# Scattering expert tiles straight into the output, each behind the scatter two tiles back

## The diff under test

The two sums and the join are gone. The first stage stores residual plus shared result in `out`, and every scatter adds to `out`. Each waits for the tile two back; where its expert differs from that of the tile before it, it also waits for that neighbour, and otherwise for the tile five back. The peeled tiles always wait for the neighbour. The flags `others` are computed for neighbours. Padding rows have an index above the bound and are dropped by the scatter. The zeroing of `sum_b` and of the spare rows goes too.

```diff
-                    sp.dma_start(sum_a[bass.ds((c - 1) * CHUNK, CHUNK), :].rearrange("(t p) d -> p t d", p=P),
+                    sp.dma_start(out[bass.ds((c - 1) * CHUNK, CHUNK), :].rearrange("(t p) d -> p t d", p=P),
                                  x1[:, :, :]).then_inc(acc_out, 16)
...
-                if turn.front:
-                    sp.dma_start(sum_b[bass.ds(c * CHUNK, CHUNK), :].rearrange("(t p) d -> p t d", p=P),
-                                 padrow[:, 0:D].unsqueeze(1).to_broadcast([P, TT, D])).then_inc(zero_out, 16)
...
-            for i in range(JOIN):
-                for n, s in enumerate(sums):
-                    sp.dma_start(part[:, n, i, :], s[0:TOKENS, :].rearrange("(p i n) d -> i p (n d)", p=P, i=JOIN)[i]
-                                 ).then_inc(part_in[i], 16)
-            sp.wait_ge(o_out, 16 * JOIN)
+            sp.wait_ge(acc_out, 16 * CHUNKS)
...
-            for i in range(JOIN):
-                act.wait_ge(summed, i + 1)
-                act.dma_start(out.rearrange("(p i n) d -> i p (n d)", p=P, i=JOIN)[i], part[:, 0, i, :]).then_inc(o_out, 16)
...
-                note(V.memset(other[:, 0:4], 1.0))
-                note(V.tensor_tensor(other[:, 4:LISTS + 2], flat[:, 2:LISTS], flat[:, 0:LISTS - 2], ALU.not_equal))
-                note(V.scalar_tensor_tensor(other[:, 2:LISTS + 2], flat[:, 0:LISTS], float(E), other[:, 2:LISTS + 2], ALU.is_ge, ALU.max))
+                note(V.memset(other[:, 0:3], 1.0))
+                note(V.tensor_tensor(other[:, 3:LISTS + 2], flat[:, 1:LISTS], flat[:, 0:LISTS - 1], ALU.not_equal))
...
-            for i in range(JOIN):
-                dve.wait_ge(part_in[i], 16 * SUMS)
-                V.tensor_tensor(part[:, 0, i, :], part[:, 0, i, :], part[:, 1, i, :], ALU.add).then_inc(summed, 1)
...
             def send(g, at, j, differ):
 
-                free = tile_done(sent, g, j, SUMS)
-                if differ is not None:
-                    back = g if j >= SUMS else g - 1
-                    free = (free[0], (differ // 2 ** ((j + GROUP // 2) % GROUP)) % 2 + back)
-                apart(pool, tile_done(put_set, g, j), tile_done(y_done, g, j), *([(free[0], free[1] * 16)] if free else []))
-                G.indirect_dma_start(out=sums[j % SUMS],
-                                     out_offset=bass.IndirectOffsetOnAxis(ap=put_now[:, at:at + 1], axis=0),
-                                     in_=ysb[:, j, :], in_offset=None, compute_op=ALU.add).then_inc(sent[j], 16)
+                change = 1 if differ is None else (differ // 2 ** ((j + GROUP // 2) % GROUP)) % 2
+                rivals = []
+                free = tile_done(sent, g, j, 2)
+                if free:
+                    rivals.append((free[0], free[1] * 16))
+                done = (g if j else g - 1) + change
+                if not isinstance(done, int) or done > 0:
+                    rivals.append((sent[(j - 1) % GROUP], done * 16))
+                apart(pool, tile_done(put_set, g, j), tile_done(y_done, g, j), *rivals)
+                G.indirect_dma_start(out=out, out_offset=bass.IndirectOffsetOnAxis(ap=put_now[:, at:at + 1], axis=0),
+                                     in_=ysb[:, j, :], in_offset=None, compute_op=ALU.add, bounds_check=TOKENS - 1,
+                                     oob_is_err=False).then_inc(sent[j], 16)
```

More of the change, by code:

```diff
@@ L55 @@
 LISTED = E * SPAN + E * P
-SUMS = 2
 PICKED = TOKENS * TOPK
-JOIN = 8
 GROUP = 4
@@ L69 @@
 SPLIT_FIRST = 12
-TABLES_SET, LISTS_SET = 10, 22
+TABLES_SET, LISTS_SET = 10, 21
 assert (GROUPS - 2 * PEEL) % RUNS == 0
@@ L144, in build @@
     listed = nc.dram_tensor("listed", (LISTED, XW), F32, kind="Internal").ap()
-    sum_a, sum_b = sums = [nc.dram_tensor(f"sum_{n}", (TOKENS + P, D), F32, kind="Internal").ap() for n in "ab"]
     ctx = ExitStack()
@@ L253, in build @@
         moe.close()
-        join = ExitStack()
-        part = sb("part", [P, SUMS, JOIN, TOKENS // JOIN // P * D], F32, join)
-        join.close()
         ring = ctx.enter_context(nc.psum_tensor("ring", [P, PAIRS, 2, CHUNK], F32))
@@ L294, in build @@
         acc_out = sem("acc_out")
-        zero_out = sem("zero_out")
         pad_out = sem("pad_out")
@@ L323, in build @@
         y_done = [sem(f"y_done{j}") for j in range(GROUP)]
-        part_in = [sem(f"part_in{i}") for i in range(JOIN)]
-        o_out = sem("o_out")
         put_set = [sem(f"put_set{j}") for j in range(GROUP)]
-        summed = sem("summed")
         vconsts = sem("vconsts")
@@ L337, in scattered @@
         def scattered(chunks):
-            return chunks * (16 * TT * TOPK) + 16
+            return chunks * (16 * TT * TOPK)
         def slot_of(turn, event):
@@ L449, in turn_ @@
                     store_acc()
-                if turn.front:
-                    sp.dma_start(sum_b[bass.ds(c * CHUNK, CHUNK), :].rearrange("(t p) d -> p t d", p=P),
-                                 padrow[:, 0:D].unsqueeze(1).to_broadcast([P, TT, D])).then_inc(zero_out, 16)
                 if turn.kind == "first":
-                    sp.dma_start(sum_a[TOKENS:TOKENS + P, :], padrow[:, 0:D]).then_inc(zero_out, 16)
                     weight_rows()
@@ L963, in product @@
                 dve.wait_ge(*silu.at(turn, event))
-                if turn.kind == "first" and not i:
-                    dve.wait_ge(id_out, scattered(0))
                 if i >= 2:
@@ L1333, in _ @@
                             pattern=[[1, P]], channel_multiplier=-1).then_inc(consts, 1)
-            pool.dma_start(sums[1][TOKENS:TOKENS + P, :], padrow[:, 0:D]).then_inc(id_out, 16)
             pool.wait_ge(vconsts, 1)
@@ L1420, in _ @@
             pool.wait_ge(acc_out, 16 * CHUNKS)
-            pool.wait_ge(zero_out, 16 * (CHUNKS + 1))
             G.memset(eh[:, :, EI:P + P // 2], 0.0).then_inc(pad_rows, 1)
```

## What the kernel has to compute

```python
# x: the residual after the first block, (4096, 256); xn = layernorm(x)
router_logits = xn @ gate_w.T
routing_probs = softmax(router_logits)
topk_w, topk_idx = top_k(routing_probs, 4)
topk_w = topk_w / topk_w.sum(axis=-1, keepdims=True)
combine = (one_hot(topk_idx, 16) * topk_w[..., None]).sum(1)
shared = silu_mul(xn @ shared_gate_up.T, 704) @ shared_down.T
shared = shared * sigmoid(xn @ shared_gate_vec.T)
for w_gu, w_d, cw in zip(expert_gate_up, expert_down, combine.T):
    sparse += silu_mul(xn @ w_gu.T, 176) @ w_d.T * cw[:, None]
out = x + shared + sparse
```

## The kernel as it stood

| | before |
|---|---|
| time, median of 3 | 1091.79 us (1091.04 to 1092.48) |
| profiled execution, its own time | 1091.76 us |
| its span | 1090.0 us |
| TensorE matmul busy | 906.6 us (83%) |
| VectorE busy | 740.1 us (68%) |
| ScalarE busy | 484.3 us (44%) |
| GpSimd busy | 609.7 us (56%) |
| HBM read, written | 59.54 MB, 65.27 MB |
| scatters into the sums | 72 and 72 |

### One profiled run, no edit

One profiled execution on the slowest core, in us unless ns is written; L12 is line 12 of the kernel. 1 busy time (PEld: TensorE's weight loads), 2 busy tenths in 40 slices (PEclk: granted clock), 3 DMA queues, 4 the chain that ended last, 5 costly groups with the idle time before them and its releaser, 6 DMA issues.

```text
span 1090.0 us, 20836 instructions
## 1 busy us (share of the span) xinstructions
PE 906.6 (83%) x5400; PEld 797.0 (73%) x5401; DVE 740.1 (68%) x1893; ACT 484.3 (44%) x1007; POOL 609.7 (56%) x479
## 2 busy tenths in 40 slices
PE   3179989989989989989989996629999999999920
PEld 2168768768778878877877884529999999989920
DVE  4774874974975965966956846957776777767723
ACT  3454525434435335335335322445565556556510
POOL 4044337538548548448448354735776777767740
PEclk9699999999999999999999997959999999999965
DMA  7940012012012102102102105676877777767769
GB/s 292 323 138 12 10 39 88 19 38 87 19 38 87 45 13 87 56 7 81 58 9 78 39 33 193 214 256 113 136 134 124 130 126 132 134 118 132 112 132 370
DMA packets 77760, 115.81 MB, mean 106 GB/s; under 512 B 8192, under 2 KB 65664, under 8 KB 77216
## 3 DMA queue, kind: packets, MB, share of 16 engines
q1 hardware_dynamic: 49648, 73.32, 21.0%
q0 software_dynamic: 26928, 37.90, 19.3%
q10 hardware_dynamic: 1152, 4.19, 0.9%
HBM read 59.54 MB, written 65.27 MB: 115 GB/s over the span
## 4 chain that ended last, share of the span: by engine, by line
PE 34%; issue 28%; POOL 23%; DVE 6%; DMA 5%; ACT 2%; SPq 1%; DVEq 0%; POOLq 0%; ACTq 0%
PE ring L493 20%; POOL listed L1397 9%; POOL hid_lo L1342 9%; PE scr L493 5%; POOL res L1390 3%; PE ring L643 3%; DMA part<-sum_b 2%; PE scr L675 1%; PE ring L660 1%; PE scr L676 1%; PE ring L661 1%; DMA sum_b<-ysb,put_now 1%; DMA wraw<-w 1%; DVE wlo L1051 1%; POOL sc L1367 1%
## 5 line engine op out<-in xcount | busy, mean ns | idle before, releaser
L1342 POOL TENSOR_TENSOR hid_lo<-hid,hid_hi 128x512 fp32r<-128x512 f32 x112 | 161.1, 1447 | 194.1 <-ACT hid_hi L745 193.7
L1409 POOL DMA_INDIRECT sum_a<-ysb,put_now x72 | 111.8, 1553 | 80.6 <-ACT ysb L871 60.5
L1397 POOL DMA_INDIRECT listed<-xrow,slot_u x128 | 134.0, 1047 | 37.1 <-issue 37.0
L493 PE MATMUL ring<-y_hi,whi 128*128 128x512 f32 x256 | 104.5, 408 | 50.7 <-DVE hid L974 26.0
L493 PE MATMUL ring<-feat_hi,whi 128*128 128x512 f32 x288 | 118.0, 410 | 17.7 <-DVE hid L974 15.1
L493 PE MATMUL ring<-whi,hid_hi 128*128 128x256 f32 x448 | 127.5, 285 | 2.1 <-POOL hid_lo L1342 2.1
L1409 POOL DMA_INDIRECT sum_b<-ysb,put_now x72 | 111.8, 1553 | 29.6 <-DMA sum_b<-ysb,put_now 16.6
L493 PE MATMUL ring<-wlo,hid_hi 128*128 128x256 f32 x448 | 126.7, 283 | 0.0
L493 PE MATMUL ring<-whi,hid_lo 128*128 128x256 f32 x448 | 126.7, 283 | 0.0
L752 ACT ACTIVATE gate<-ring 128x512 f32<-128x512 f32 x112 | 66.2, 598 | 115.9 <-PE ring L493 115.8
L745 ACT CAST hid_hi<-hid 128x512 fp32r<-128x512 f32 x112 | 69.0, 618 | 108.4 <-DVE hid L974 108.1
(11 more groups left out here) (210 smaller groups left out, 2332.3 us busy)
## 6 DMA issues: line engine op xcount, KB each, us to landing
xg<-listed SPq DMA_DIRECT2D x144, 144.0 KB
eraw<-w_rows SPq DMA_DIRECT2D x16, 608.0 KB, 9.5
w_rows<-w_up SPq DMA_DIRECT2D x1, 5632.0 KB, 23.0
xin<-x SPq DMA_DIRECT2D x8, 512.0 KB, 3.5
sum_b<-padrow SPq DMA_DIRECT2D x8, 512.0 KB, 3.8
sum_a<-x SPq DMA_DIRECT2D x8, 512.0 KB, 3.0
part<-sum_a SPq DMA_DIRECT2D x8, 512.0 KB, 12.0
part<-sum_b SPq DMA_DIRECT2D x8, 512.0 KB, 13.5
```

The costliest lines, as they stand in the source:

```text
L493: mm = pe.matmul(out, lhs[a], rhs[b], start=first and n == 0, stop=last and n == 2)
L1342: G.tensor_tensor(hid_lo[:, f, :], hid[:, silu.events[turn.kind].index(event) % 2, :], hid_hi[:, f, :].bitcast(F32), ALU.subtract).then_in ...
L1397: G.indirect_dma_start(out=listed, out_offset=bass.IndirectOffsetOnAxis(ap=slot_u[:, i:i + 1], axis=0), in_=xrow[:, i // TOPK, :], in_offs ...
L1409: G.indirect_dma_start(out=sums[j % SUMS], out_offset=bass.IndirectOffsetOnAxis(ap=put_now[:, at:at + 1], axis=0), in_=ysb[:, j, :], in_of ...
```

## Expected

The prediction took TensorE to set the expert phase's pace, about 2.1 us a tile, until ordered scatters became slower. Its terms, -35 + 26 + 46 + 12 = +49 us, gave 1140 us, range 1110 to 1172 us.

## On the chip

New time over old: 1.0554, so slower.

The change makes the kernel slower. The median went from 1092.13 us (1091.04 to 1094.48, 4 runs) to 1156.39 us (1155.24 to 1160.53, 4 runs), a ratio of 1.0554 with a 95% interval of 1.0501 to 1.0607. The profiled execution after the change took 1156.61 us with a span of 1154.8 us, 64.8 us more than the span before.

A forecast was written before the change was run, and what follows sets the result against it.

The forecast's parts named there:

- The join of 35 us: After the last scatter: reading both partial sums, adding and writing go away, -35 us, all of it on the path.
- The zeroing of the second sum: Zeroing of the second sum, removed by the change: claimed to lie off the path, with no term in the sum.
- Waiting for two back: Some 128 middle tiles: 4.6 us between dependent scatters gives 2.3 us a tile over TensorE's 2.1, +26 us.
- A neighbour wait: 15 changes of expert and five peeled tiles at the start: 2.3 us more each, not won back, +46 us.
- The ten tiles at the end: Last ten peeled tiles, mostly padding: scatters go one by one at perhaps 3.6 us instead of 2.35, about +12 us.
- The way to the other side: Expert phase: shorter landings make 4.2 us suffice, buffers absorb part of neighbour waits; +30 against -35, near 1087 us; faster: 0.11.

## Looking back

### Why the time rose, and what of the prediction held

**The main cause is the order that one destination needs: a wait for the tile two back on every scatter, and a wait for the neighbour at changes of expert and on the tiles outside the loop.** From first to last scatter they turned 311.1 into 401.0 us, 89.9 more, and the join that they pay for was worth 34.5. Each wait alone costs about as much as the other. With two back alone added to the kernel before, first to last scatter took 345.8 us, 34.7 more, and the kernel 1135.1 us against 1094.7 us on the same chip. With the wait inside an expert loosened to three back and the neighbour waits kept, the changed kernel took 349.9 us there, 38.8 more than the kernel before, and 1103.9 us instead of 1156.4 us in all. The remaining 16.4 us come only when both are there. They divide differently over the stage: inside the loop two back alone cost 35.5 us and the neighbour waits alone 14.3; the other 24.5 us of the neighbour waits lie on the first five gaps and the last nine.

The prediction was 1140 us, in 1110 to 1172; measured were 1156.4 us. Step by step:

**The join of 35 us goes, all of it on the path: right.** From the start of the last scatter to the end of the span 38.9 us became 4.4 us. With the join alone taken out it was 5.4 us.

**The zeroing of the second sum is off the path: not contradicted.** No run gained from its absence. Kernels with it and without it had their first scatter between 746.8 and 749.4 us, and the kernel before, which has it, at 740.0 and 743.1 us.

**Waiting for two back gives 2.3 us a tile, +26 us: right in mechanism, too small.** The estimate took 4.6 us from a scatter to the one that waits for it. That is nearly the least: in the changed kernel, away from the changes of expert, a scatter started 4.96 us after the tile two before it on average, with 4.58 as the least. With two back as the only new wait it was 4.88 us, and tiles 5 to 134 grew by 35.5 us, from 278.0 to 313.5 us. That is 0.28 us a tile over the 2.15 us of before, where the prediction had 0.2. The mis-sized term is the landing. The prediction went by two pairs of scatters, 4.72 and 4.48 us apart, the second with a landing of 3.71 us at the quiet end. By the semaphore updates of the traces, over the 99 loop tiles away from changes of expert, it took 3.98 us on average with two back alone; the sequencer added 0.78 us at the least, and 0.12 us were left for everything else, a tile that came late or GpSimd still busy with the scatter before: 4.88 in all. In the changed kernel the three were 3.94, 0.94 and 0.08 us, and 80 of the 99 scatters started within 0.05 us of that least. So nearly always the tile stood ready and the order set the pace. Landings were as long in the same tiles of the kernel before, 3.97 us; what makes some of them longer is open.

The engines ahead are held by the scatters. ScalarE writes result buffer j only when the scatter four back has landed, and the tiles behind stand in its queue. The waits of the changed kernel from 730 to 1155 us (total in us, times, longest):

```profile
ACT ysb L853 <- DMA out<-ysb,put_now: 127.5, 76, 4.4
POOL out L1381 <- DMA out<-ysb,put_now: 126.8, 62, 3.6
DVE xt_lo L1226 <- ACT xt_hi L846: 125.2, 72, 5.8
```

In the kernel before, ScalarE waited 2.3 us for scatters in all. Since the tile stood ready for most scatters, these waits are a result of the slow chain; no run with more buffers was made.

**A neighbour wait costs a further 2.3 us and nothing wins it back, 15 changes of expert and five tiles outside the loop at the start, +46 us: right beside the wait for two back, and shown to depend on it.** The 15 gaps with a neighbour wait in the middle were 4.5 us long on average. They cost 31.1 us, 2.1 us each, beside the wait for two back. Without it the same 15 gaps cost 14.3 us, 0.95 each, since GpSimd can then send every 1.86 us against TensorE's 2.1 and works off the backlog. This interaction, 31.1 - 14.3 = 16.8 us, belongs to neither wait alone. The first five gaps took 23.3 instead of 12.0 us, +11.3 us where 11.5 had been reckoned.

**The ten tiles at the end go one by one at perhaps 3.6 us, +12 us: right.** Their nine gaps took 33.1 instead of 21.1 us. Dropping the padding rows helped: with the same waits, but two sums and those rows written to spare rows, the nine gaps took 40.3 us.

**What was not in the sum: the stretch ahead of the first scatter, +9.4 us in the first pair of profiles and +4.4 us in a second pair.** TensorE's granted clock from 100 to 700 us was 0.98 and 0.97 before, 0.96 and 0.96 after. Two profiles of the kernel before differ by 3.1 us here, and with nothing but the later scatters' waits edited its first scatter started at 748.9 us instead of 740.0, at 0.96. So most or all of this need not be the change's; the rest is open. The terms then add up: 9.4 + 11.3 + 66.6 + 12.0 - 34.5 = 64.8 us, the difference of the spans, where the prediction had 0 + 11.5 + 60.5 + 12 - 35 = 49.

**The way to the other side, landings that get shorter under less load so that 4.2 us suffice: did not occur.** The DMA engines were less busy (0.62 instead of 0.76 from 780 to 1020 us), and yet landings took 3.94 us on average where they had taken 3.97, and, away from the changes of expert, no scatter followed the one two before it in less than 4.58 us. The chain of the changed kernel shows landing and sequencer between two scatters two tiles apart (start, duration, what; some small pieces of the sequencer are left out):

```profile
859.36 3.80 DMA out<-ysb,put_now
...
863.39 0.49 issue
863.88 0.12 POOLq L340
864.00 0.10 issue
864.11 3.77 DMA out<-ysb,put_now
```

Landing is mostly not the moving of bytes. A scatter that moved no row at all took 2.7 us where a full one took 3.8 us. Behind three partly filled last tiles of an expert, whose padding rows are dropped, the neighbour's gap was as short as 3.85 to 4.02 us; with the padding rows written to spare rows the same three gaps were 4.52 to 4.55 us. The Trainium skill, "DMA: Bandwidth & Descriptors", section "Anatomy of one DMA — SWDGE (gpsimd) path", says this in general: a DMA has a fixed part of about 2.0 us that doesn't shrink with its size, mostly the receipt of the write. The trace agrees that the larger part is fixed, but not on the figure: from the start of GpSimd's instruction, which lasts 1.55 us of it, that part is 2.7 us here. What it consists of no run here shows.

The destination had no part. With the same waits, but two sums and the join kept, tiles 5 to 134 took 342.1 us against 344.6 us with the one output, and the kernel 1196.4 us.

Why the waits can't all go is a matter of the sum: two adding scatters on their way at once that share a token could lose one of the additions. The Trainium skill, "DMA: Bandwidth & Descriptors", section "Two DMAs through the same engine are not ordered", says that only the completion semaphore orders two of them. No run here tried it without. But tiles of one expert share no token, and between them the order protects nothing. Nor does it between tiles that are only padding. Loosening it inside an expert gave back 51.1 us of the stage. Of the neighbour waits' 24.5 us outside the loop, nearly all order tiles of one expert or of padding alone (of the first five gaps only the one before tile 4 is a change of expert). My estimate from these gaps is that dropping such waits too would take some 20 us more off the 1103.9 us and bring the kernel below the 1094.7 us of the kernel before on that chip; no run tried it.

### What to carry to other kernels

Before an accumulation is moved into one destination, multiply the round trip of one dependent scatter (here 4.6 us at the least, landing plus re-issue) by the share of tiles that will wait, and compare a chain k deep, round trip over k, with the pace of the engine that feeds it: 2.3 us against 2.1 looks like a little and took away all the slack with which other waits had been absorbed. Take the landing as an average over the loaded stage: 3.98 us there, against one landing of 3.71 at the quiet end, made 2.4 us of the 2.3. Order only what can collide, and where an occasional full wait must stay, see that the issuing engine is faster than its feeder between such waits. A tail that is visible as one block, here 35 us, is matched by less than 0.3 us on each of 130 tiles.

### What the runs showed of the hardware

- An indirect scatter with addition of 128 rows of 1 KB took GpSimd 1.55 us and landed 3.8 us after its start in the median, 3.9 to 4.0 us on average in the loaded stage; with all 128 rows out of bounds GpSimd still took 1.55 us and the scatter landed after 2.7 us.
- Alternating between two destination tensors or using one made no difference clear of noise to how fast ordered scatters followed each other: 342.1 and 344.6 us for the same 129 gaps.
- With both waits in force TensorE waited more, and its granted clock fell too. The windows of the kernel before and of the changed one:

```profile
780.00:1020.00 240.00, 232.37 (x1669) 225.80 (x1668) 172.40 (x668) 138.05 (x444) 172.34 (x112) 0.99 0.76 129
```

```profile
780.00:1020.00 240.00, 205.37 (x1374) 194.37 (x1374) 142.69 (x550) 112.39 (x367) 142.97 (x92) 0.95 0.62 104
```

TensorE was busy 232.37 of 240 us at a mean granted clock of 0.99 before, 205.37 us at 0.95 after. With two back alone it was busy 215.21 us at 0.99. In the changed kernel the scatters set the pace, so the lower clock should have cost little; no run separates it.

- Executions of the one kernel before lay between 1089.9 and 1103.0 us on one chip, with a granted clock of 0.939 and 0.926 over the span.
